# Two-part fp32r one-hot placement of experts 0 and 1, and a second LayerNorm by accumulated sums and squares on ScalarE

**Profiler page.** One profiled execution on the slowest core, in us unless ns is written; L12 is line 12 of the kernel. 1 busy time (PEld: TensorE's weight loads), 2 busy tenths in 40 slices (PEclk: granted clock), 3 DMA queues, 4 the chain that ended last, 5 costly groups with the idle time before them and its releaser, 6 DMA issues.

```text
span 146.6 us, 2687 instructions
## 1 busy us (share of the span) xinstructions
PE 136.8 (93%) x989; PEld 120.2 (82%) x989; DVE 110.2 (75%) x255; ACT 53.9 (37%) x112; POOL 39.4 (27%) x62
## 2 busy tenths in 40 slices
PE   7999999899998999999989989999999999999920
PEld 7899929678887988788879989999989898989710
DVE  0995999987787905799988364999999989867520
ACT  3253715622178600211222033373728182735000
POOL 7320708000004000225454400003260543522140
PEclk9999999999999999999999999999999999999997
DMA  4999999999930000931212225939798999110001
GB/s 114 260 312 364 236 315 390 386 387 382 378 115 7 0 0 4 420 152 34 61 51 75 62 79 187 337 87 384 276 378 269 401 304 389 52 63 27 4 34 53
DMA packets 14997, 28.70 MB, mean 196 GB/s; under 512 B 1991, under 2 KB 3219, under 8 KB 14852
## 3 DMA queue, kind: packets, MB, share of 16 engines
q1 hardware_dynamic: 13092, 25.80, 51.7%
q0 software_dynamic: 1760, 2.58, 5.7%
q10 hardware_dynamic: 128, 0.10, 0.3%
HBM read 23.78 MB, written 5.51 MB: 200 GB/s over the span
## 4 chain that ended last, share of the span: by engine, by line
PE 72%; DVE 15%; issue 4%; ACT 2%; DMA 2%; POOL 1%; DVEq 0%; POOLq 0%
PE pair L1352 20%; PE pair L1130 8%; PE pair L1178 7%; PE pair L1313 6%; PE pair L1373 5%; PE pair L1375 5%; PE pair L1374 5%; PE pair L1207 3%; PE pair L1098 2%; DVE rows L845 2%; DMA edge_i<-in_src_dram 2%; DVE stats L848 2%; PE pair L1339 2%; PE pair L1050 2%; DVE wexp_xsT L771 1%
## 5 line engine op out<-in xcount | busy, mean ns | idle before, releaser
L1352 PEld LDWEIGHTS pair<-wexp_xsT,w_sb 128*128 128x128 f32 x256 | 29.6, 192 | 1.1 <-issue 0.6
L1352 PE MATMUL pair<-wexp_xsT,w_sb 128*128 128x128 f32 x256 | 29.8, 275 | 0.5 <-DVE flags L925 0.5
L489 POOL DMA_INDIRECT out_dram<-ring_xs x8 | 15.7, 1965 | 43.2 <-DVE ring_xs L972 43.2
L751 DVE TENSOR_TENSOR ring_xs<-iota_b,key_d 125x1260 bf16<-125x1260 bf16 (+3 forms) x32 | 22.6, 759 | 1.5 <-PE pair L1178 1.2
L1207 PE MATMUL pair<-hx,wt_fill 125*125 125x265 f32 (+1 forms) x100 | 23.1, 387 | 0.0
L1207 PEld LDWEIGHTS pair<-hx,wt_fill 125*125 125x125 f32 x100 | 18.4, 188 | 2.9
L909 DVE TENSOR_TENSOR w_lo<-w_sb,w_hi 128x2048 fp32r<-128x2048 f32 x8 | 18.3, 2289 | 2.6 <-ACT w_hi L614 2.6
L1130 PE MATMUL pair<-wg,xnT 128*125 128x256 f32 (+1 forms) x80 | 19.7, 393 | 0.0
L614 ACT CAST w_hi<-w_sb 128x2048 fp32r<-128x2048 f32 x8 | 15.1, 1898 | 12.2 <-PE pair L1375 12.2
L1130 PEld LDWEIGHTS pair<-wg,xnT 128*125 128x125 f32 x80 | 14.4, 188 | 2.5 <-ACT xnT L530 0.2
L1178 PEld LDWEIGHTS pair<-ring_xs 125*126 125x126 bf16 x194 | 12.4, 138 | 1.3 <-DVE hx L784 0.6
(11 more groups left out here) (145 smaller groups left out, 194.9 us busy)
## 6 DMA issues: line engine op xcount, KB each, us to landing
w_sb<-in_L_ffn_W_dram SPq DMA_DIRECT2D x16, 1024.0 KB, 11.2
xs_dram<-wt_fill SPq DMA_DIRECT2D x1, 2068.0 KB, 13.4
ring_xs<-xs_dram SPq DMA_DIRECT2D x8, 258.5 KB, 5.0
ring_xs<-in_L_ffn_b_dram SPq DMA_DIRECT2D x1, 2048.0 KB, 6.9
rows<-in_x_dram SPq DMA_DIRECT2D x5, 224.0 KB, 7.1
wg<-in_L_gnn_W_dram SPq DMA_DIRECT2D x2, 512.0 KB, 6.1
wt_fill<-in_L_gnn_b_w_dram SPq DMA_DIRECT2D x1, 250.0 KB
rows<-in_x_dram SPq DMA_DIRECT2D x1, 130.0 KB
```

The lines of the kernel that those rows point to most:

```text
L489: pool.indirect_dma_start(out=out, out_offset=bass.IndirectOffsetOnAxis(ap=xs[:, e, TOK:TOK + 1].bitcast(U32), axis=0), in_=xs[:, e, 0:D], ...
L751: ins = nc.vector.tensor_tensor(to[:, :, c0:c0 + w].rearrange("p c (w t) -> p c w t", t=2), iota_b[0:CH, i0:i0 + w].rearrange("p (w t) -> ...
L1352: last = nc.tensor.matmul(to, w1_sb[:, e % WBUF, k, f * 128:(f + 1) * 128], xsT[:, e % 2, k, :], start=(k == 0), stop=(k == KB - 1))
```

**Old kernel.**

| | before |
|---|---|
| time, median of 3 runs (lowest, highest) | 148.38 us (148.36, 148.43) |
| the profiled execution: its own time, its span | 148.38 us, 146.6 us |
| mean granted TensorE clock | 0.994 |
| PE, VectorE, ScalarE, GpSimd busy | 136.8, 110.2, 53.9, 39.4 us |
| placing products (L1313), records | 80, 0.115 us each in the chain |
| 512-column fp32r product of the second layer (L1373), in the chain | 0.23 us |
| accumulator read of ScalarE (L628), mean | 186 ns |
| shift of the second LayerNorm on GpSimd (L470), mean, and idle before it | 335 ns, about 0.2 us |
| first record of the first expert layer (L1352), start | 86.17 us |

**Task.**

```python
def _L0_gnn_ref(nodes, edge_index, W, b_w, a, b_a):
    h = nodes @ W + b_w
    e = leaky_relu((h @ a[:512])[dst] + (h @ a[512:])[src] + b_a, 0.2)
    w = jnp.exp(e)
    denom = segment_sum(w, dst, 625)
    return segment_sum((w / denom[dst])[:, None] * h[src], dst, 625)

def _L0_ffn_ref(x, Wr, br, W1, b1, W2, b2):
    probs = softmax(xt @ Wr + br)
    G, idx = max(probs), argmax(probs)
    h1 = relu(einsum('nh,ehf->nef', xt, W1) + b1)
    eo = einsum('nef,efh->neh', h1, W2) + b2
    return G[:, None] * take(eo, idx)

x = x + _L0_gnn_ref(_layernorm(x), ...)
x = x + _L0_ffn_ref(_layernorm(x)[None], ...)
```

**Patch.** The one-hot products for experts 0 and 1 take both experts at once: 256 columns instead of twice 128. They are done in fp32r, on two parts of the row block: `xn_hi`, a copy rounded on ScalarE, and `xn_lo`, the difference, formed on VectorE ahead of the next block's sums. PSUM is laid out by chunk of the width instead of by expert; ScalarE copies two chunks out, VectorE the other two, and the first layer waits for both. For blocks 0 to 3 the sum for the second LayerNorm comes from the accumulator of the addition, the squares from a ScalarE pass, and the variance step moves from VectorE to GpSimd; the last block keeps its statistics instructions. In `find_slot` the float slot is written before the gate and the integer slot. The rank product of the last block comes after the placing of blocks 0 to 3, where it was in the middle of block 2.

```diff
--- before.py
+++ after.py
@@ -41,7 +41,6 @@
 NBAT = -(-NCH // BAT)
 EARLY_AGG = (152,) * NB
 BUSY_START = 13
-BEFORE_ORDER = 5
 EVICT_AT = {3: (0, 1), 9: (2,), 10: (3,), 11: (4,), 12: (5,), 13: (6,)}
 SMALL_AFTER = 10
 STATS_AT = {1: 2, 2: 3, 4: 4}
@@ -132,7 +131,9 @@
         ring = ring_xs[:, :].bitcast(BF16).rearrange("p (s w) -> p s w", s=RING)
         xs = ring_xs[:, 0:NE * ROW].rearrange("p (e r) -> p e r", e=NE)
         b2_bc = ring_xs[:, NE * ROW:NE * (ROW + D)].rearrange("p (e n) -> p e n", e=NE)
-        hot_near = ring_xs[0:BP, NE * (ROW + D):NE * (ROW + D) + NB * NEAR * CAP].rearrange("p (b n) -> p b n", b=NB)
+        hot_near = over("ring_xs", NE * (ROW + D), "hot_near", [BP, NB, NEAR * CAP])
+        xn_hi = over("wexp_xsT", 0, "xn_hi", [BP, NB, D])
+        xn_lo = over("xn", 0, "xn_lo", [BP, NB, D])
         xs_n, xsT, h1T = (wexp_xsT[:, i * 2 * D:(i + 1) * 2 * D] for i in range(3))
         xs_n = xs_n.rearrange("p (s n) -> p s n", s=2)
         xsT = xsT.rearrange("p (s k n) -> p s k n", s=2, k=KB)
@@ -169,6 +170,7 @@
         flags = sb("flags", [1, 2], I32)
         stats = sb("stats", [BP, 2, 6])
         mv = sb("mv", [BP, NB, 2])
+        sums = sb("sums", [BP, NB])
         rstd1 = sb("rstd1", [BP, NB])
         vare = sb("vare", [BP, 2, NB])
         std1 = sb("std1", [BP, NB])
@@ -302,9 +304,13 @@
         first_redone = sem("first_redone")
         agg_half = sem("agg_half")
         agg_done = sem("agg_done")
+        mean2_ready = sem("mean2_ready")
+        squares2_ready = sem("squares2_ready")
         xn2_ready = sem("xn2_ready")
+        xn_hi_ready = sem("xn_hi_ready")
+        xn_lo_ready = sem("xn_lo_ready")
         hot_near_made = sem("hot_near_made")
-        near_placed = [sem(f"near_placed{i}") for i in range(NEAR)]
+        near_placed = [sem(f"near_placed{i}") for i in range(2)]
         over_made = sem("over_made")
         over_summed = sem("over_summed")
         over_flag = sem("over_flag")
@@ -464,7 +470,11 @@
 
             def inv_std2(b):
 
-                pool.wait_ge(var_ready, NB + b + 1)
+                if b < NB - 1:
+                    pool.wait_ge(squares2_ready, b + 1)
+                    link(nc.gpsimd.tensor_scalar(vare[:, 1, b:b + 1], rows[:, b, VAR:VAR + 1], 1.0 / D, EPS, ALU.mult, ALU.add))
+                else:
+                    pool.wait_ge(var_ready, NB + 1)
                 link(nc.gpsimd.tensor_tensor(rows[:, b, RSTD:RSTD + 1], vare[:, 1, b:b + 1], minus_half[:, :], ALU.pow))
                 pool.sem_inc(rstd_ready, 1)
                 nc.gpsimd.tensor_scalar(shift1[:, 1, b:b + 1], rows[:, b, MEAN:MEAN + 1], rows[:, b, RSTD:RSTD + 1],
@@ -616,6 +626,17 @@
             high_w2(0)
             high_w2(1)
 
+            def squares_of_row(b):
+
+                act.wait_ge(mean2_ready, b + 1)
+                nc.scalar.activation(xn[:, b, :], rows[:, b, 0:D], ACT.Square, bias=rows[:, b, MEAN:MEAN + 1], scale=-1.0,
+                                     accum_out=rows[:, b, VAR:VAR + 1]).then_inc(squares2_ready, 1)
+
+            def high_row(b):
+
+                act.wait_ge(xn2_ready, b + 1)
+                nc.scalar.copy(xn_hi[:, b, :], xn[:, b, :]).then_inc(xn_hi_ready, 1)
+
             def normalise_row(b):
 
                 act.wait_ge(shift_ready, b + 1)
@@ -629,7 +650,10 @@
                                      accum_out=gsum[:, b:b + 1]).then_inc(gates_exp, 1)
 
             for b in range(NB):
+                if b < NB - 1:
+                    squares_of_row(b)
                 normalise_row(b)
+                high_row(b)
                 gate(b)
 
             def round_act(r):
@@ -642,15 +666,14 @@
                     nc.scalar.copy(xsT[:, e % 2, :, :],
                                    xsT_bank[e % 2][:, :].rearrange("p (k n) -> p k n", k=KB)).then_inc(xsT_ready, 1)
 
-                def copy_near(i):
-
-                    act.wait_ge(near_placed[i], 1)
-                    nc.scalar.copy(xsT[:, i, :, :],
-                                   near_bank[i][:, :].rearrange("p (k n) -> p k n", k=KB)).then_inc(xsT_ready, 1)
+                def copy_near():
+
+                    act.wait_ge(near_placed[0], 1)
+                    nc.scalar.copy(xsT[:, :, 0:2, :], near_bank[0][:, :].rearrange("p (k s n) -> p s k n", k=2, s=2)).then_inc(
+                        xsT_ready, 1)
 
                 if static:
-                    copy_near(0)
-                    copy_near(1)
+                    copy_near()
                 else:
                     copy_xsT(0)
                 for e in range(NE):
@@ -843,10 +866,10 @@
                     invert_den(b)
                     halves = rows[:, b, 0:D].rearrange("p (t n) -> p t n", t=2)
                     nc.vector.scalar_tensor_tensor(halves, pair[0:BP, :, AGG0:AGG0 + HALF], rden, halves, ALU.mult,
-                                                   ALU.add).then_inc(x2_ready, 1)
+                                                   ALU.add, accum_out=sums[:, b:b + 1]).then_inc(x2_ready, 1)
                     dve.wait_ge(x2_ready, b + 1)
-                    link(nc.vector.bn_stats(stats[:, 0, :], rows[:, b, 0:D]))
-                    link(nc.vector.bn_aggr(rows[:, b, MEAN:MEAN + 2], stats[:, 0, :]))
+                    nc.vector.tensor_scalar(rows[:, b, MEAN:MEAN + 1], sums[:, b:b + 1], 1.0 / D, None,
+                                            ALU.mult).then_inc(mean2_ready, 1)
                 else:
 
                     dve.wait_ge(agg_half, 1)
@@ -863,7 +886,8 @@
                             link(ins)
                         link(nc.vector.bn_stats(stats[:, t, :], half))
                     link(nc.vector.bn_aggr(rows[:, b, MEAN:MEAN + 2], stats[:, :, :].rearrange("p s c -> p (s c)")))
-                nc.vector.tensor_scalar(vare[:, 1, b:b + 1], rows[:, b, VAR:VAR + 1], EPS, None, ALU.add).then_inc(var_ready, 1)
+                    nc.vector.tensor_scalar(vare[:, 1, b:b + 1], rows[:, b, VAR:VAR + 1], EPS, None,
+                                            ALU.add).then_inc(var_ready, 1)
                 nc.vector.scalar_tensor_tensor(raw[:, b, :], pair[0:BP, 0, 0:NE], rden, base_l[:, b, :], ALU.mult,
                                                ALU.add).then_inc(raw_ready, 1)
 
@@ -888,20 +912,26 @@
                 nc.vector.tensor_scalar(hot_near[:, b, :], iota_g[0:BP, 0:NEAR * CAP], slot_f[:, b:b + 1], None,
                                         ALU.is_equal).then_inc(hot_near_made, 1)
 
+            def low_row(b):
+
+                dve.wait_ge(xn_hi_ready, b + 1)
+                nc.vector.tensor_tensor(xn_lo[:, b, :], xn[:, b, :], xn_hi[:, b, :].bitcast(F32),
+                                        ALU.subtract).then_inc(xn_lo_ready, 1)
+
             def find_slot(b):
 
-                dve.wait_ge(gates_exp, b + 1)
-                nc.vector.reciprocal(rows[:, b, GATE:GATE + 1], gsum[:, b:b + 1])
                 dve.wait_ge(hot_ready, b + 1)
                 dve.wait_ge(ranks_done, b + 1)
                 link(nc.vector.tensor_tensor_reduce(out=prod[:, b, :], in0=rank_bank[0:BP, b * NE:(b + 1) * NE],
                                                     in1=hot[:, b, :], scale=1.0, scalar=BASE, op0=ALU.mult, op1=ALU.add,
                                                     accum_out=rank[:, b:b + 1]))
                 link(nc.vector.tensor_scalar(over[:, b:b + 1], rank[:, b:b + 1], BASE + CAP, FAR, ALU.is_ge, ALU.mult))
+                nc.vector.scalar_tensor_tensor(slot_f[:, b:b + 1], rank[:, b:b + 1], emin[:, b:b + 1], over[:, b:b + 1],
+                                               ALU.add, ALU.add).then_inc(slot_f_ready, 1)
+                dve.wait_ge(gates_exp, b + 1)
+                nc.vector.reciprocal(rows[:, b, GATE:GATE + 1], gsum[:, b:b + 1])
                 nc.vector.scalar_tensor_tensor(slot_i[:, b:b + 1], rank[:, b:b + 1], emin[:, b:b + 1], over[:, b:b + 1],
                                                ALU.add, ALU.add).then_inc(slots_ready, 1)
-                nc.vector.scalar_tensor_tensor(slot_f[:, b:b + 1], rank[:, b:b + 1], emin[:, b:b + 1], over[:, b:b + 1],
-                                               ALU.add, ALU.add).then_inc(slot_f_ready, 1)
 
             def split_w2(e):
 
@@ -913,11 +943,14 @@
             dve.wait_ge(minus_br_made, 1)
             dve.wait_ge(base_scaled, 1)
             for b in range(NB):
+                if b >= 1:
+                    low_row(b - 1)
                 add_gnn(b)
                 if b >= 1:
                     find_slot(b - 1)
                     place_near(b - 1)
                 choose(b)
+            low_row(NB - 1)
             find_slot(NB - 1)
             place_near(NB - 1)
             nc.vector.tensor_reduce(novr[:, :], over[:, :], AX_X, ALU.add).then_inc(over_made, 1)
@@ -975,6 +1008,9 @@
                 if static:
 
                     dve.sem_inc(xs_n_ready, NEAR)
+                    dve.wait_ge(near_placed[1], 1)
```

(30 more changed lines are left out.)

**Effect.** New time over old: 1.0449, so slower.

| | before | after |
|---|---|---|
| time, median (lowest, highest), us | 148.41 (148.36, 148.69) | 155.38 (154.19, 155.54) |
| span of the profiled execution, us | 146.6 | 153.6 |
| mean granted TensorE clock | 0.994 | 0.953 |
| PE, VectorE, ScalarE, GpSimd busy, us | 136.8, 110.2, 53.9, 39.4 | 137.6, 110.6, 59.7, 40.2 |
| placing products, records | 80 | 40 |

The changed kernel takes 1.0449 times as long (95% interval 1.0395 to 1.0502): 7 us slower. VectorE's busy time hardly changed. So it is not the amount of work that made the time, but when it is done and at which clock.

What follows compares the result with a forecast made beforehand. VectorE was taken to bound the kernel at 4.47 us a block. Four longer loops cost 7.6 us, the tail gives back about 1.1, so plus 6.5: 154.9 us, range 151.8 to 157.4.

Steps and rivals of the forecast that it cites:

- a loop through three engines: Each block's round through VectorE, ScalarE and GpSimd: 6.4 us, about 1.9 over 4.47; four cost 7.6 us.
- one way out: Handshakes hide behind VectorE's other work, block stays at 4.5 us, only the tail's gain left: 147.3 us; faster 0.07.
- a little clock: TensorE's new gaps may cost a little clock; no size was given.
- the move of the statistics to other engines: Block path: 1.0 us off for statistics; 0.3 added for accumulator read and mean, 1.0 for squares, 0.5 for GpSimd's variance step.
- Copy (0.63) and subtraction (0.69): In each block's loop, 0.65 us added for the rounded copy and 0.7 us for the subtraction.
- The tail: From the last block's denominator to the first expert layer, 10.7 us before: gives back about 1.1 us.
- Half the products: Placing on TensorE: 80 records become 40 of 256 columns, 4.6 us in all, last block 0.9 us instead of 1.8.

**Why the prediction was right, and which of its steps missed.**

The prediction said 154.9 us, slower; 155.38 were measured. Its mechanism, a loop through three engines in each block, holds. One of its terms was mis-sized, and another, the clock, was named but put at nothing; the two nearly cancelled.

**The main cause.** VectorE subtracts the rounded copy from the row block ahead of the next block's sums, and so waits in each block until ScalarE has squared, GpSimd has taken the power, and ScalarE has normalised and rounded. Per block this loop takes 5.78 us, where VectorE's own work took 4.47. Moving only this subtraction, behind the slots of its block, took the kernel from 155.38 to 152.07 us; with TensorE's gaps filled, so that its clock stayed up on both sides, the move took it from 152.90 to 149.55. That is 3.3 of the 7 us either way. The forecast named one way out, that these waits hide behind VectorE's other work and a block stays at 4.5 us; it did not come, as VectorE stands idle for 0.83 and 0.75 us in a block.

**The second cause, called "a little clock".** In the trace after the change TensorE stands idle for 1.8 us ahead of the rank product of block 3 and again ahead of the last block's products, with shorter gaps around, and the granted clock drops from 1.00 to 0.50, from 2.4 to 1.2 GHz, once from 81.1 to 84.5 us and once from 87.9 to 94.7 us. It hit the last block's eight products (2.1 us against 1.2 with the gaps filled) and the first layers of experts 0 and 1 (8.88 against 7.41 us). Filling the gaps with 13 products that nothing reads took the kernel from 155.38 to 152.90 us, and with the subtraction moved from 152.07 to 149.55: 2.5 us both times. The Trainium skill, "TensorE: Matmul & The Clock Gate", section "What's actually happening", gives these two levels and ties them to how busy the engine has been; the 0.50 and 1.00 of these stretches agree.

**The step that was mis-sized: the loop.** It was forecast at 6.4 us a block, and its four turns at 7.6 us over before. It measured 5.78; the last block's first step on VectorE, its denominator, started 5.8 us later. The term that was off is the move of the statistics to other engines: 1.0 us taken off the path and 1.8 added (mean and accumulator read 0.3, squares 1.0, GpSimd's variance step 0.5), 0.8 net. In the traces 1.2 us went, from the end of the addition to GpSimd's power, and 1.4 came (mean 0.17, squares 0.82, variance step 0.24, and the passing from engine to engine between them), 0.2 net. With the statistics put back on VectorE in the changed kernel a block still took 5.65 us, 0.13 less. The path taken over from before also held a longer shift on GpSimd (0.42 against 0.31 us). Copy (0.63) and subtraction (0.69) came out as forecast.

**The tail.** A gain of 1.1 us after the last block was forecast. At the lower clock 0.3 us of it were left. With the gaps filled the way from the last block's denominator (81.10) to the expert layers (90.54) was 9.4 us against about 10.7 before, a gain of 1.2 to 1.3: the term was right for the clock that it assumed.

**What balanced.** The loop was taken about 1.8 us too long, and the clock, for which the sum held nothing, cost 2.5. The forecast came within 0.5 us of the time by this, which is luck, and not because each term was right.

**The statistics.** The forecast counted the move of squares and variance to other engines as part of the loop. Alone, on the kernel before, it made no difference (148.49 against 148.64 us; ratio 0.9966 to 1.001): what VectorE saved in each block turned into a wait for GpSimd's result, and a block stayed at 4.5 us. Taken back out of the changed kernel it made none either (155.52 against 155.38 us).

**Half the products, little gain.** The placing products really fell from 80 records of 0.115 us to 40 of about 0.12 us at the full clock. But of the 80, the first 40 (76.0 to 80.6 us) ran while TensorE would otherwise have waited for the choice of the last block's experts, which VectorE finished at 80.49 us, and cost next to nothing. That step, in the timeline of before:

```profile
80.26 0.23 DVE L882 TENSOR_SCALAR hot<-cand,emin 125x8 bf16<-125x8 f32 x1
```

The other 40 (81.0 to 85.6 us) did stand ahead of the expert layers. In their place the last row now waits for its rounded copy (0.63 us) and its subtraction before its slots are found, so that 1.2 to 1.3 us of gain are left at the full clock.

**What stays open.** With the subtraction moved and the gaps filled the kernel is still 0.9 us above before. In both runs with the subtraction moved, GpSimd's steps on a column of 125 numbers took 0.8 and 1.1 us instead of 0.2 and 0.6 while VectorE's subtraction ran beside them, and the blocks took 4.8 to 5.0 us. With only the statistics moved, on the kernel before, no subtraction runs beside these steps: a block took 4.50 us, and the last block began at 75.62 us instead of 76.95 with the subtraction moved and no gaps filled. These are 1.33 us, and GpSimd's two steps, added over the three blocks between, differ by 1.34. After the last block began, GpSimd's shift took 0.98 us instead of 0.39 in the same way. So the longer steps, 1.9 us in all, can hold more than the remainder; that the kernel would be faster than before without them is an estimate that no run tried. Nor was the rank product's move to behind the placing of blocks 0 to 3 tried alone; in the trace after the change that product ends at 86.7 us, and VectorE is free to use it only at 87.4.

**What to carry to other kernels.**

Where engines run in order, ask of each inserted instruction not how long it is but what it waits for, and what stands behind it on its engine: a subtraction of 0.69 us cost 3.3 us because the next block's sums stood behind its wait. An engine that is full becomes part of a round trip once its next input hangs on its last output by way of two other engines; sum the round trip and compare it with the busy time per block. Gaps that such a loop opens on TensorE can be paid a second time through its clock, here with 2.5 us, and a run with the gaps filled separates the two.

**What the runs showed of the hardware.**

- The clock can fall though TensorE is never idle for long: in the changed kernel no gap between 56 us and the falls was longer than about 1.8 us. The first fall came at 81.1 us, with products running again for 1.1 us, the second at 87.9 us within a gap. With the subtraction moved to behind the slots, the clock stayed at 1.00 until 85.9 us and then fell just ahead of the expert stage, whose first two layers took 10.10 us instead of 7.4. Less waiting earlier did not mean less loss: filling the gaps gave 2.5 us in either kernel.
- While a VectorE subtraction with both inputs in SBUF ran beside them, GpSimd's small instructions took 0.5 to 0.6 us longer: 0.82 us instead of 0.22 and 1.09 instead of 0.57, beside a subtraction of 0.68 us. The Trainium skill, "SBUF — State Buffer", section "Who interferes with whom", says that a VectorE instruction with two SBUF inputs contends with a GpSimd instruction that reads SBUF; these rows agree.
- An accumulated sum cost VectorE almost nothing in the chain: the addition with its accumulator read took 0.77 us there, without it 0.76.
